# Eight head groups of a graph layer gathered from the input during table preparation, and the sums cleared by ScalarE and a DMA

## The chip, the cores and the metric

One Trainium2 chip, one core of it. The metric is the device time of one launch in microseconds (us).

## What is computed

A two-layer graph network over N = 12,500 nodes and E = 200,000 edges with 128 features, all float32. `src` and `dst` are the edges' ends, sorted by `dst`. Cut to what matters here:

```python
# layer 0
msg    = relu(concat(x[src], edge_attr) @ W_msg + b_msg)       # per edge
mean   = segment_sum(msg, dst) / max(counts, 1)                # per node
h      = concat(x, mean) @ W_upd + b_upd                       # then LayerNorm, relu, residual, LayerNorm -> x1
# layer 1
hW     = gelu(layer_norm(x1)) @ W_conv
agg    = segment_sum(hW[src] * dinv[src] * dinv[dst], dst)     # then an MLP, residual, LayerNorm -> out
```

Because `concat(x[src], edge) @ W_msg` is `(x @ W_msg[:128])[src] + edge @ W_msg[128:]`, the kernel can multiply x once for each node, keep the product as a table in DRAM, and gather rows of the table for each edge.

## The kernel before, in words

**Three stages.** A preparation builds `table0 = x @ wm[0] + b_msg` in DRAM and the index tables in SBUF. Then `together(0)` runs layer 0 and `together(1)` runs layer 1. Between stages all engines meet at a barrier (`sem.join()`).

**Preparation.** 25 batches (`BATCHES`) of 512 nodes, the first of 212. SyncE loads a batch of x (`load`, L310, six batches ahead, eight buffers), TensorE transposes it (`transpose_x`, L383), ScalarE copies the transpose out of PSUM (`copy_x`, L364), TensorE multiplies it by `wm[:, 0]` (`times_wm`, L391), VectorE adds the bias (`table_rows`, L462, four buffers `tb`), and SyncE stores it (`store`, L315). Eight batches are unrolled as a head, and beside them run the index tiles: `dst` and `src` come in as rows of 512 edges for a group (391 groups, `QUADS` = 4 blocks of up to 128 groups), are cast to float32 (`dst` by VectorE, L442; `src` by Pool, L331), transposed by TensorE (L412) and written by VectorE as `rel` and `srci` (L474). `EVAC` is the order of these eight tiles, of which `tiles_beside` gives each head step its share. After the head VectorE works out the flags that choose the path (`conditions`, L478 to L501; L483 and L484 copy `least` to `base_f` and `base_i`). ScalarE issues the loads of the late weights (`weights`, L369) in the head. Pool, after its cast, zeroes `row` (the counts, one partition of 12,564 floats, L334) and `sums` (128 x 12,564, L335), then masks the tail of `rel` (L338).

**Layer 0.** 391 groups of 512 edges (`GROUP`), in J = 4 columns of 128. The stages of a group k, each with its lag in steps: ScalarE issues the load of the edge features (`load_edges`, L605, lag -2, four buffers) and lays the indices of group k+6 (`lay_indices`, L612, which waits until the gather of the same slot eight groups earlier has landed); Pool gathers four columns, one indirect DMA of 128 rows each (`gather`, L590, eight slots in `got`, each waiting for the `add` eight groups back); TensorE transposes the edges (L725), ScalarE copies them (`copy_edges`, L715), TensorE multiplies them (`times_wm`, L732), VectorE adds the gathered rows (`add`, L774), ScalarE applies relu (L719), TensorE sums by segment with a one-hot matrix (`segment`, L752, L757), and VectorE adds the window to `sums` and `row` (`flush`, L783, L787). Each engine takes its stages in a fixed order within a step (`run_together`). From group 23 on, one column of one group in sixteen is fetched by SyncE as 128 single rows (`fetch_single`, L652, after the numbers `xs` have been loaded, L628 and L643) and copied by ScalarE (`put_half`). So Pool issues 391 x 4 - 23 = 1541 gathers in layer 0. Every sixteen steps a batch of nodes goes through its own stages (`node_stages_0`), beside the groups.

**Layer 1** gathers in the same way from `table1`, with its first gathers after layer 0's last batch of nodes and a barrier.

Of the kernel before, what the change touches and what calls it, by code (L numbers as in the profile page):

```python
# [25 lines left out]
F32 = mybir.dt.float32  # L26
# [27 lines left out]
AHEAD = 6  # L54
COLS = 4
# [107 lines left out]
def build(nc, x, src, dst, edge, Wm, bm, Wu, bu, gamma, beta, g1, b1ln, Wc, bconv, g2, b2ln, W1, b1, W2, b2, out):  # L163
    ctx = ExitStack()
    sp, pool, act, pe, dve = nc.sync, nc.gpsimd, nc.scalar, nc.tensor, nc.vector
    with ctx:
# [33 lines left out]
        xs = sb("xs", [1 + COLS, OWN_GROUPS, P], I32)  # L200
# [19 lines left out]
        one_eps = sb("one_eps", [P, 2])  # L220
        GA, BE, BCV, BU, BM, G1, B1 = range(7)
# [28 lines left out]
        with ExitStack() as ph:  # L250
# [11 lines left out]
            xT = sb("xT", [P, 2, J, P], F32, ph)  # L262
            tb = sb("tb", [P, 4, J, D], F32, ph)
# [12 lines left out]
            flag_ok, srcf_ok = sem("flag_ok"), sem("srcf_ok")  # L276
            x_in = [sem(f"x_in{s}") for s in range(8)]
# [17 lines left out]
            EVAC = [(w, q) for w in range(2) for q in range(QUADS)]  # L295

            def tiles_beside(t):


                return [n for n in range(2 * QUADS) if 2 + min(n, QUADS + (n - QUADS) // 2) == t]  # L300
# [3 lines left out]
            with nc.Block() as block:  # L304
# [17 lines left out]
                def _(_):  # L322
# [7 lines left out]
                    pool.wait_ge(ids_in[1], 16 * 4)  # L330
                    pool.tensor_copy(idf[:, 1, 0:QUADS - 1, :], ids[:, 1, 0:QUADS - 1, :]).then_inc(srcf_ok, 1)  # L331
                    pool.tensor_copy(idf[0:QROWS[-1], 1, QUADS - 1, :], ids[0:QROWS[-1], 1, QUADS - 1, :]
                                     ).then_inc(srcf_ok, 1)
                    pool.memset(row, 0.0).then_inc(zero_ok, 1)  # L334
                    pool.memset(sums[:], 0.0).then_inc(zero_ok, 1)  # L335
# [3 lines left out]
                                       pattern=[[0, J]], channel_multiplier=-1).then_inc(rel_ok, 1)  # L339

                @block.scalar
                def _(_):
# [4 lines left out]
                    whole = QUADS - 1  # L347
                    for w in range(2):
                        act.dma_start(ids[:, w, 0:whole, :], flat[w][0:whole * P * GROUP]
# [15 lines left out]

                    def weights(t):

                        for to, what in late[2 * (t - 2):2 * (t - 1)] if t >= 2 else []:
                            act.dma_start(to, what).then_inc(weights_in, 16)  # L369

                    st.run(act, BATCHES, [(0, copy_x)], beside=weights)

                @block.tensor
                def _(_):
                    pe.wait_ge(ident_ok, 2)
                    pe.wait_ge(early_in, 32)
# [18 lines left out]
                    def index_tiles(t):  # L395
                        for n in tiles_beside(t):
                            w, q = EVAC[n]
                            if w == 0:

                                pe.wait_ge(lobc_ok, q + 1)  # L400
                                if q >= 1:
                                    pe.wait_ge(small_ev, q)
# [1037 lines left out]
```

## Time and profile before

| what | value |
|---|---|
| median of 3 runs | 3886.8 us (3885.46 to 3889.01) |
| profiled execution, its own time | 3883.74 us |
| span of that execution, first to last instruction | 3879.8 us |
| mean granted TensorE clock | 0.698 |
| busy: PE, DVE, ACT, POOL | 2515.2, 1955.7, 1829.7, 2843.3 us |

The profiled execution's time is 3.94 us more than its span and 3.06 us less than the median. Times in the rows are us from the span's start unless marked ns. PE is TensorE's matmuls and transposes, DVE VectorE, ACT ScalarE, POOL GpSimd; a name with q (SPq, ACTq) is the issue of DMAs by that engine's queue. A granted clock of 1.00 is TensorE at its upper level (2.4 GHz) and 0.50 at its lower (1.2 GHz). An L number is a line of the kernel.

### The profile page before, as it was taken

To read this page: it belongs to the slowest core of one execution; us is meant where nothing else is said; L and a number is where in the kernel's file an instruction comes from. 1 tells how busy PE (TensorE), PEld (TensorE's weight loads), DVE (VectorE), ACT (ScalarE), POOL (GpSimd) and SP (SyncE) were. 2 spreads that over 40 slices of the span, in tenths; PEclk is the share of its full clock that TensorE was granted. 3 is DMA by queue.
4 is the path that set the end of the run, shared out by engine and by line. 5 is a ranking of instruction groups with operands and counts; after the bars stand their busy time and mean duration, and the time that the engine had idled before them with its cause. 6 is when DMAs were issued, how large, how long until landed. Compare 5 with 4: busy or idle time off the path is not lost. (4 is left out here: it accounts for less than half of the span.)

```text
span 3879.8 us, 104413 instructions
## 1 busy us (share of the span) xinstructions
PE 2515.2 (65%) x15247; PEld 2244.8 (58%) x15247; DVE 1955.7 (50%) x9756; ACT 1829.7 (47%) x10061; POOL 2843.3 (73%) x2999
## 2 busy tenths in 40 slices
PE   5777777767777776777665556556655655655655
PEld 5666666767666666666554445445544544544544
DVE  4445544554445444554354555555555555555552
ACT  2333333333333333333335665665665666666662
POOL 4777777777777777777747777777777777777774
PEclk7888877787877888878775555655555655655656
DMA  7444444344444444444642222222222222222221
GB/s 186 118 115 117 118 122 116 113 119 121 116 113 116 124 117 113 116 118 119 101 84 61 61 64 62 63 64 62 60 67 61 61 67 61 61 67 61 61 66 42
DMA packets 207403, 354.39 MB, mean 91 GB/s; under 512 B 78282, under 2 KB 86229, under 8 KB 206788
## 3 DMA queue, kind: packets, MB, share of 16 engines
q0 software_dynamic: 95552, 195.88, 20.1%
q10 hardware_dynamic: 58798, 104.82, 9.6%
q1 hardware_dynamic: 52438, 48.44, 4.8%
q14 instruction: 589, 4.83, 0.4%
q8 instruction: 26, 0.43, 0.1%
HBM read 323.28 MB, written 25.60 MB: 90 GB/s over the span
## 5 line engine op out<-in xcount | busy, mean ns | idle before, releaser
L590 POOL DMA_INDIRECT both_got<-table,both_idx x2986 | 2818.6, 944 | 983.1 <-issue 883.8
L752 PE MATMUL both_window<-both_hot,both_got 128*128 128x64 f32 x3128 | 690.9, 397 | 755.0 <-issue 443.4
L752 PEld LDWEIGHTS both_window<-both_hot,both_got 128*128 128x128 f32 x3128 | 643.1, 305 | 824.5 <-issue 534.9
L686 ACT COPY both_cols_t<-table_t 128x1 f32 x7680 | 819.0, 187 | 477.2 <-issue 476.2
L686 DVE COPY both_cols_t<-table_t 128x1 f32 x4608 | 553.1, 154 | 409.4 <-issue 408.5
L774 DVE TENSOR_TENSOR both_msg<-both_ps_p,both_got 128x512 f32<-128x512 f32 x391 | 270.0, 690 | 926.8 <-DMA both_got<-table,both_idx 730.1
L719 ACT ACTIVATE both_msg<-both_msg 128x512 f32<-128x512 f32 x391 | 246.1, 629 | 969.8 <-DVE both_msg L774 958.0
L752 PE MATMUL both_window<-both_hot,both_msg 128*128 128x64 f32 x3128 | 474.8, 303 | 304.9 <-DVE both_hot L763 151.5
L752 PEld LDWEIGHTS both_window<-both_hot,both_msg 128*128 128x128 f32 x3128 | 451.0, 222 | 340.2 <-DVE both_hot L763 168.6
L732 PE MATMUL both_ps_p<-wm,both_eaT 128*128 128x128 f32 x3128 | 509.5, 317 | 0.0
L732 PEld LDWEIGHTS both_ps_p<-wm,both_eaT 128*128 128x128 f32 x3128 | 478.1, 233 | 0.0
L725 PE MATMUL both_ps_e<-ident,both_ea 128*128 128x128 f32 x1564 | 306.3, 328 | 129.4 <-ACT both_eaT L715 108.6
L783 DVE TENSOR_TENSOR sums<-both_window,sums 128x64 f32 x782 | 174.3, 223 | 388.5 <-PE both_window L752 281.5
L763 DVE TENSOR_TENSOR both_hot<-rel,both_fixed 128x256 f32<-128x256 f32 x782 | 322.0, 412 | 75.5 <-issue 56.9
L725 PEld LDWEIGHTS both_ps_e<-ident,both_ea 128*128 128x128 f32 x1564 | 204.5, 164 | 160.3 <-ACT both_eaT L715 103.0
L715 ACT COPY both_eaT<-both_ps_e 128x512 f32<-128x512 f32 x391 | 226.7, 580 | 144.9 <-PE both_ps_e L725 143.4
L612 ACT COPY both_idx<-srci 128x4 int32 (+1 forms) x782 | 147.6, 190 | 86.8 <-issue 52.9
L868 ACT ACT_TABLE_LOAD x100 | 128.3, 1283 | 1.8
L1217 PE MATMUL both_ps_z<-both_w,both_fT 128*128 128x128 f32 (+1 forms) x800 | 126.5, 306 | 0.4 <-ACT both_fT L1206 0.4
L757 PE MATMUL both_window<-both_hot,ones_bf 128*1 128x64 bf16 x1564 | 114.8, 198 | 0.0
L1217 PEld LDWEIGHTS both_ps_z<-both_w,both_fT 128*128 128x128 f32 (+1 forms) x800 | 105.7, 203 | 14.1 <-issue 2.7
L956 PE MATMUL both_ps_t<-ones_row,both_cr 1*128 1x1 f32 (+1 forms) x200 | 49.5, 364 | 96.1 <-ACT both_cr L909 95.3
(138 smaller groups left out, 2059.9 us busy)
## 6 DMA issues: line engine op xcount, KB each, us to landing
both_ea<-in_edge_attr ACTq DMA_DIRECT2D x390, 256.0 KB
both_single<-table SPq DMA_DIRECT2D x5888, 0.5 KB
both_got<-table,both_idx POOLq DMA_INDIRECT x2986
xb<-in_x SPq DMA_DIRECT2D x24, 256.0 KB, 6.4
table<-tb SPq DMA_DIRECT2D x24, 256.0 KB, 3.8
both_xb<-in_x SPq DMA_DIRECT2D x24, 256.0 KB
x_dram<-both_x SPq DMA_DIRECT2D x24, 256.0 KB
table<-both_u SPq DMA_DIRECT2D x24, 256.0 KB
```

The lines of the kernel that those rows point to most:

```text
L590: pool.indirect_dma_start(out=got[:, s, j, :], out_offset=None, in_=table, in_offset=bass.IndirectOffsetOnAxis(ap=idx[:, s, j:j + 1], axis ...
L612: act.copy(idx[:, s, :], srci[:, bass.ds(se.item(i, k), 1), :].rearrange("p a j -> p (a j)")).then_inc(idx_ok, 1)
L686: copied = act.copy(to, row_of) if eng is act else dve.tensor_copy(to, row_of)
L715: act.copy(eaT[:, k % 2], ps_e[:]).then_inc(ea_c, 1)
L719: act.activation(msg[:, k % 4], msg[:, k % 4], ACT.Relu).then_inc(relu_ok, 1)
L725: last = pe.transpose(ps_e[:, j, :], ea[:, k % 4, j, :], ident[:])
L732: last = pe.matmul(ps_p[k % 2][:, j, :], eaT[:, k % 2, j, :], wm[:, 1, :], start=True, stop=True)
L752: last = pe.matmul(win_sum[k % 2], rows, hot[:, k % 4, j, :], start=(j == 0), stop=(j == J - 1))
L763: dve.tensor_tensor(hot[:, k % 4], spread(at, [P, J, WINDOW]), spread(win_at.unsqueeze(1), [P, J, WINDOW]), ALU.is_equal).then_inc(hot_ok, 1)
L774: dve.tensor_tensor(msg[:, k % 4], ps_p[k % 2][:], got[:, s], ALU.add).then_inc(add_ok, 1)
L783: dve.tensor_tensor(to, win_sum[k % 2], to, ALU.add).then_inc(flushed, 1)
L1217: last = pe.matmul(ps_o[0:part, j, :], fT[:, q, j, 0:part], w2[:, q, :], start=False, stop=(q == 3))
```

## The change

The indices of the first 128 groups are loaded first of all and turned into `srci` ahead of the rest. With them Pool, during the preparation, gathers the rows of x itself (not of the table, which is not there yet) for groups 0 to 7: 32 indirect DMAs into the eight slots of `got`, which therefore lives across stages. In layer 0 those eight groups take no gather: TensorE transposes the raw rows, ScalarE copies them, TensorE multiplies them by `wm[:, 0]` and accumulates onto the edge product, and VectorE adds only the bias. The bank for the raw transposes is that of `h`, which the first batch of nodes takes over. Pool zeroes nothing any more: ScalarE clears 512 columns of `sums` per batch of the preparation, and at the end a DMA copies a cleared row of `sums` into `row`. ScalarE also casts the rest of `src`. The index tile of the first 128 groups leaves `EVAC`. To make room, `xs`, `xT` and `tb` share one buffer.

```diff
+HEAD = SLOTS
+ZERO = 512
...
-            EVAC = [(w, q) for w in range(2) for q in range(QUADS)]
+            EVAC = [(w, q) for w in range(2) for q in range(w, QUADS)]
...  (Pool, preparation)
-                    pool.wait_ge(ids_in[1], 16 * 4)
-                    pool.tensor_copy(idf[:, 1, 0:QUADS - 1, :], ids[:, 1, 0:QUADS - 1, :]).then_inc(srcf_ok, 1)
-                    pool.tensor_copy(idf[0:QROWS[-1], 1, QUADS - 1, :], ids[0:QROWS[-1], 1, QUADS - 1, :]
-                                     ).then_inc(srcf_ok, 1)
-                    pool.memset(row, 0.0).then_inc(zero_ok, 1)
-                    pool.memset(sums[:], 0.0).then_inc(zero_ok, 1)
+                    pool.wait_ge(first_ok, 1)
+                    for g in range(HEAD):
+                        for j in range(J):
+                            pool.indirect_dma_start(
+                                out=got[:, g, j, :], out_offset=None, in_=x,
+                                in_offset=bass.IndirectOffsetOnAxis(ap=srci[:, g, j:j + 1], axis=0)
+                            ).then_inc(head_in[g], 16)
                     pool.wait_ge(rel_ok, 1)
...
+                    for g in range(HEAD):
+                        pool.wait_ge(head_in[g], 16 * J)
+                    nums = [s.num for s in head_in]
+                    pool.dma_reset(range(min(nums), max(nums) + 1))
...  (ScalarE, preparation)
+                    act.dma_start(ids[:, 1, 0, :], src[0:P * GROUP].rearrange("(g e) -> g e", e=GROUP)).then_inc(first_in, 16)
...
+                        act.copy(to, spread(nil[:], [P, ZERO if is_loop(i) or k < SUMS // ZERO else SUMS - k * ZERO])
+                                 ).then_inc(zero_ok, 1)
...
+                        if t == 4:
+                            act.wait_ge(ids_in[1], 16 * 4)
+                            act.copy(idf[:, 1, 1:whole, :], ids[:, 1, 1:whole, :]).then_inc(srcf_ok, 1)
+                            act.copy(idf[0:QROWS[-1], 1, whole, :], ids[0:QROWS[-1], 1, whole, :]).then_inc(srcf_ok, 1)
...
-                    st.run(act, BATCHES, [(0, copy_x)], beside=weights)
+                    act.wait_ge(const_ok, 10)
+                    st.run(act, BATCHES, [(0, copy_x), (0, clear_sums)], beside=weights)
+                    act.wait_ge(zero_ok, BATCHES)
+                    act.dma_start(row, sums[0:1, :]).then_inc(row_in, 16)
+                    act.wait_ge(row_in, 16)
...  (TensorE and VectorE, preparation)
+                    pe.wait_ge(first_f, 1)
+                    first = idf[:, 1, 0, :].rearrange("g (p j) -> g j p", j=J)
+                    for j in range(J):
+                        last = pe.transpose(ps_s[:, j * P:(j + 1) * P], first[:, j, :], ident[:])
+                    last.then_inc(first_t, 1)
...
+                    dve.wait_ge(first_in, 16)
+                    dve.tensor_copy(idf[:, 1, 0, :], ids[:, 1, 0, :]).then_inc(first_f, 1)
+                    dve.wait_ge(first_t, 1)
+                    dve.tensor_copy(srci[:, 0:P, :].rearrange("p g j -> p j g"), ps_s[:].rearrange("p (j g) -> p j g", j=J)
+                                    ).then_inc(first_ok, 1)
...  (layer 0)
+            def transpose_raw(i, k):
+                if not is_head(i, k):
+                    return
+                se.reuse(pe, raw_c, i, k, 1)
+                for j in range(J):
+                    last = pe.transpose(raw_bank[:, j, :], got[:, k, j, :], ident[:])
+                last.then_inc(raw_t, 1)
+
+            def copy_raw(i, k):
+                if not is_head(i, k):
+                    return
+                se.reuse(act, pre_ok, i, k, 2)
+                act.wait_ge(raw_t, k + 1)
+                act.copy(rawT[:, k % 2], raw_bank[:]).then_inc(raw_c, 1)
...
+                if raw_bank is not None and k < HEAD:
+                    return 0
...
+                if head:
+                    pe.wait_ge(raw_c, k + 1)
+                for j in range(J):
+                    last = pe.matmul(ps_p[k % 2][:, j, :], eaT[:, k % 2, j, :], wm[:, 1, :], start=True, stop=not head)
+                    if head:
+                        last = pe.matmul(ps_p[k % 2][:, j, :], rawT[:, k % 2, j, :], wm[:, 0, :], start=False, stop=True)
...
-                          "act": [(-2, load_edges), (-AHEAD, lay_indices), (0, copy_edges), (1, relu)],
-                          "pe": [(0, transpose_edges), (1, times_wm), (2, segment)],
+                          "act": [(-2, load_edges), (-AHEAD, lay_indices), (0, copy_raw), (0, copy_edges), (1, relu)],
+                          "pe": [(0, transpose_raw), (0, transpose_edges), (1, times_wm), (2, segment)],
```

## Rows read from the trace of the kernel before

**Rows 1.** The page's group of the gathers: count, busy, mean ns, idle before.

```profile
L590 POOL DMA_INDIRECT both_got<-table,both_idx x2986 | 2818.6, 944 | 983.1 <-issue 883.8
```

**Rows 2.** Pool in order of time: start, us, instruction [idle before <-releaser].

```profile
72.64 1.12 POOL L590 DMA_INDIRECT both_got<-table,both_idx  x1 [32.81 <-ACT both_idx L612]
...
1995.37 0.94 POOL L590 DMA_INDIRECT both_got<-table,both_idx  x1 [0.30 <-issue]
2036.84 0.94 POOL L590 DMA_INDIRECT both_got<-table,both_idx  x1 [40.52 <-ACT both_idx L612]
```

**Rows 3.** All engines in order of time, preparation, 29 to 43 us.

```profile
29.00 10.56 POOL L335 MEMSET sums<- 128x12564 f32 x1
...
32.45 7.33 DVE L483 COPY base_f<-least 1x391 f32<-1x391 f32 x1
...
39.71 0.34 DVE L484 CAST base_i<-least 1x391 int32<-1x391 f32 x1
...
42.23 1.29 DVE L462 TENSOR_TENSOR tb<-ps_m,bcv 128x512 f32<-128x512 f32 x2 [0.53 <-issue]
```

**Rows 4.** VectorE at the start of the preparation, in order of time.

```profile
9.47 0.96 DVE L442 CAST idf<-ids 128x1536 f32<-128x1536 int32 x1 [6.79 <-DMA ids<-in_dst]
```

**Rows 5.** The loop of the preparation in order of time, one step.

```profile
58.07 1.06 PE L391 MATMUL ps_m<-wm,xT 128*128 128x128 f32 x8
58.27 0.58 ACT L364 COPY xT<-ps_x 128x512 f32<-128x512 f32 x1 [0.74 <-PE ps_x L383]
...
59.40 1.06 PE L391 MATMUL ps_m<-wm,xT 128*128 128x128 f32 x8
```

**Rows 6.** Line L947, a strided copy: count, duration ns min/median/max, first and last.

```profile
L947 ACT COPY both_aS<-sums x24: 566/1108/1110, 125.5 to 1955.5; 128x512 f32 x21, 128x512 f32<-128x512 f32 x2, 128x212 f32<-128x212 f32 x1
```

**Rows 7.** Busy time by stretch, with granted clock (PEclk), DMA share and GB/s last.

```profile
50.00:58.00 8.00, 8.00 (x75) 8.00 (x74) 4.17 (x7) 3.51 (x6) 0.00 (x0) 1.00 0.83 282
...
92.00:100.00 8.00, 6.82 (x36) 6.39 (x36) 2.67 (x7) 3.11 (x8) 6.14 (x7) 0.50 0.52 147
```

**Rows 8.** Line L874 beside Pool's gathers: count, duration ns min/median/max.

```profile
L874 DVE TENSOR_SCALAR both_nrm<-both_z,both_n_mv,both_n_rs x88: 328/344/568, 2108.0 to 3656.7; 128x128 f32<-128x128 f32 x84, 53x128 f32<-53x128 f32 x4
```

**Rows 9.** The end of the preparation on ScalarE, in order of time.

```profile
64.98 0.59 ACT L364 COPY xT<-ps_x 128x512 f32<-128x512 f32 x1 [0.80 <-PE ps_x L383]
...
71.49 0.19 ACT L612 COPY both_idx<-srci 128x4 int32<-128x4 int32 x1 [5.93 <-PEq L189]
```

**Rows 10.** The page's DMA issues: count, KB each, median us from issue to landing.

```profile
table<-tb SPq DMA_DIRECT2D x24, 256.0 KB, 3.8
```

**Rows 11.** The start of layer 0, all engines in order of time.

```profile
74.48 1.11 PE L725 MATMUL both_ps_e<-ident,both_ea 128*128 128x128 f32 x4 [7.55 <-DMA both_ea<-in_edge_attr]
...
83.06 1.12 PE L725 MATMUL both_ps_e<-ident,both_ea 128*128 128x128 f32 x4 [3.91 <-DMA both_ea<-in_edge_attr]
...
91.69 0.69 DVE L774 TENSOR_TENSOR both_msg<-both_ps_p,both_got 128x512 f32<-128x512 f32 x1 [18.85 <-DMA both_got<-table,both_idx]
...
92.95 0.18 ACT L612 COPY both_idx<-srci 128x4 int32<-128x4 int32 x1
```

**Rows 12.** SyncE's wait for the numbers `xs`: total, times, longest.

```profile
SPq L645 <- DMA xs<-in_src: 17.8, 1, 17.8
```

**Rows 13.** TensorE in layer 0, one period at the lower clock, one at the upper.

```profile
95.36 1.11 PE L725 MATMUL both_ps_e<-ident,both_ea 128*128 128x128 f32 x4
...
97.97 1.81 PE L752 MATMUL both_window<-both_hot,both_msg 128*128 128x64 f32 x8
...
100.01 1.12 PE L725 MATMUL both_ps_e<-ident,both_ea 128*128 128x128 f32 x4
...
104.36 0.66 PE L725 MATMUL both_ps_e<-ident,both_ea 128*128 128x128 f32 x4
...
106.89 0.66 PE L725 MATMUL both_ps_e<-ident,both_ea 128*128 128x128 f32 x4
```

**Rows 14.** SyncE's fetches of single rows, from 96.7 us.

```profile
96.71 53.18 SPq L652 DMA_DIRECT2D both_single<-table  x104
```

More of the change, by code:

```diff
@@ L199, in build @@
         row = table_t[0:1, :]
-        xs = sb("xs", [1 + COLS, OWN_GROUPS, P], I32)
+        shared = sb("shared", [P, OWN_GROUPS * P], I32)
+        xs = shared[0:1 + COLS, :].rearrange("a (m r) -> a m r", r=P)
         rel = sb("rel", [P, GROUPS, J])
@@ L220, in build @@
         one_eps = sb("one_eps", [P, 2])
+        nil = sb("nil", [P, 1])
+        got = sb("got", [P, SLOTS, J, D])
         GA, BE, BCV, BU, BM, G1, B1 = range(7)
@@ L276, in build @@
             flag_ok, srcf_ok = sem("flag_ok"), sem("srcf_ok")
+            first_in, first_f, first_t, first_ok = sem("first_in"), sem("first_f"), sem("first_t"), sem("first_ok")
+            head_in, row_in = [sem(f"head_in{g}") for g in range(HEAD)], sem("row_in")
             x_in = [sem(f"x_in{s}") for s in range(8)]
@@ L507, in build, with edge_stages @@
             sem.join()
-        def edge_stages(layer, ph, sem, se, win_at, own=None, by_sp=False):
+        def edge_stages(layer, ph, sem, se, win_at, own=None, by_sp=False, raw_bank=None):
             L = sem.name
@@ L551, in edge_stages, with is_head @@
                 numbers_in = sem("numbers_in")
+            if raw_bank is not None:
+                rawT = sb(L + "rawT", [P, 2, J, P], F32, ph)
+                raw_t, raw_c = sem("raw_t"), sem("raw_c")
+            def is_head(i, k):
+                return raw_bank is not None and not is_loop(i) and k < HEAD
+            def transpose_raw(i, k):
[11 more added lines that the diff above has]
+                act.copy(rawT[:, k % 2], raw_bank[:]).then_inc(raw_c, 1)
             def has_single(k):
@@ L608, in lay_indices @@
                 s = k % SLOTS
-                if not se.first(i, k, SLOTS):
+                if not se.first(i, k, SLOTS) and (is_loop(i) or landed(i, k - SLOTS) > 0):
                     after(act, turn_act, got_in[s], landed(i, k - SLOTS))
@@ L767, in add @@
                 s = k % SLOTS
-                dve.wait_ge(got_in[s], landed(i, k))
+                if not is_head(i, k):
+                    dve.wait_ge(got_in[s], landed(i, k))
                 if has_single(k):
@@ L773, in add @@
                 se.reuse(dve, seg_ok, i, k, 4)
-                dve.tensor_tensor(msg[:, k % 4], ps_p[k % 2][:], got[:, s], ALU.add).then_inc(add_ok, 1)
+                rows = spread(bcv[:, BM:BM + 1, :], [P, J, D]) if is_head(i, k) else got[:, s]
+                dve.tensor_tensor(msg[:, k % 4], ps_p[k % 2][:], rows, ALU.add).then_inc(add_ok, 1)
             def flush(i, k):
@@ L804, in edge_stages @@
                                  (-1, lambda i, k: put_half(1, i, k))] + stages["act"]
-            return stages, gathers_end, flushed, counted, seg_ok, numbers_in if by_sp else None
+            return stages, gathers_end, flushed, counted, seg_ok, numbers_in if by_sp else None, \
+                raw_c if raw_bank is not None else None
         def normalise(ph, sem, n):
@@ L928, in product_x @@
                 st.reuse(pe, c["u"], i, k, 1)
+                if raw_c is not None and not is_loop(i) and k == 0:
+                    pe.wait_ge(raw_c, HEAD)
                 for j in range(J):
@@ L1304, in together @@
                 nodes, ended, weights, weights_ready = node_part(layer, ph, sem, st, summed, vector_at, flushed,
-                                                                     layer == 0, own)
+                                                                     layer == 0, own, bank, raw_c)
                 with nc.Block() as block:
```

37 lines of the change are left out of this document (22 added, 15 removed).

## The prediction, made before the change had run

> **What bounds the kernel now.** I read the page's groups first. Pool's gathers have more busy time than any other group, and the idle time before them is nearly all "issue" [rows 1]: Pool sits between two gathers without waiting for anyone. So the second view is Pool alone in order of time. Layer 0 has 1541 gathers (391 x 4 - 23), the first at 72.64 and the last at 1995.37 [rows 2]. That is 1922.73 / 1540 = 1.2485 us from start to start, the 0.94 of a gather and 0.30 of issue. A single wait of some length would spoil that quotient, so there is none: **from its first gather to its last, layer 0 is Pool's issue rate and nothing else.** What follows (the last batch of nodes, the barrier, 41.47 us to layer 1's first gather) hangs on Pool's last gather, and layer 1 starts when that is done. Hence three things decide: when layer 0 starts, when Pool can start inside it, and how many gathers it issues.
>
> The third view is the preparation in order of time. It has no gather, Pool is idle for 32.81 us before layer 0, and the reader is to look for what holds the chain of table batches. One place stands out: VectorE's copy L483 takes 7.33 us where the cast after it, of the same 391 elements, takes 0.34. It ends when Pool's clearing of `sums` ends (29.00 + 10.56 = 39.56), and the table's next bias add waits for it until 42.23 [rows 3]. Later the loop is TensorE's: the products of two batches start 59.40 - 58.07 = 1.33 us apart, with ScalarE busy for 0.58 of it and idle for 0.74 [rows 5].
>
> **The change, part by part.**
>
> *Gathers taken out of layer 0.* 32 x 1.2485 = 39.95 us off Pool's stream: -39.95.
>
> *The same gathers in the preparation.* They need the first 128 groups' indices: a load, a cast, four transposes and a copy. VectorE idles for 6.79 us until 9.47 [rows 4], where its part (a third of the cast L442, 0.32, and a copy of about one us) fits. With Pool starting at 10 to 13, its 32 gathers end by 53, and the stage ends past 60. They cost 0, under the table batches; without that cover each us late would be a us of layer 0's start. In bandwidth: 64 KB per 1.2485 us is 52 GB/s on top of 282 GB/s at a DMA share of 0.83 [rows 7]; full would be about 340, the sum is 334. Close, but only while both run. I take 0 and keep up to 4 us for the range.
>
> *The clearing of sums leaves Pool.* The stall goes: 7.33 - 0.34 = 6.99 us, -6.99, as all that follows in that chain moves with it. One rule of the Trainium skill bears on whether it really goes (SBUF — State Buffer, "Who interferes with whom"): a VectorE copy in a two-port mode and a GpSimd instruction exclude each other for the whole instruction. The stall above agrees with it. It speaks against the change too, as gathers now run where the clearing was: by it L483 and L484 could each wait for a gather, 2 x 0.94 = 1.9 us. Whatever rule holds, the row nearest is VectorE's L874 among gathers: median 344 ns, longest 568 [rows 8], so 0.22 us at most. I cost it at 0, and 1.9 would not leave the range.
>
> *Load order.* 256 KB of `src` go ahead of `dst`. At 282 GB/s [rows 7] that is 0.9 us later for `dst`, on which VectorE's chain waits [rows 4]: +0.9. One index tile less after it and the cast of `src` on ScalarE, which Pool did before, I put at 0 together: each is one or two us beside other work, and opposite in sign.
>
> *Clearing by ScalarE.* 25 contiguous copies of 512 columns; L364 is of that size and takes 0.58. The loop's period of 1.33 has 0.74 idle on ScalarE [rows 5], so it fits with 0.16 to spare: 0. The other bound is a strided copy of the same size, 1.108 [rows 6]: 0.58 + 1.11 - 1.33 = 0.36 over, in 17 steps 6.1 us. The clear writes contiguously, so I take 0.
>
> *The row by DMA.* ScalarE issues it after its last clear, about 65.6 + 0.6 + 0.3 = 66.5 in the old times; the next stage begins at 71.49 [rows 9], held by the stores of the last table batches, which take 3.8 each [rows 10]. If 50 KB of one partition land as fast, it is hidden: 0. The other bound is the slowest load in the trace, the numbers of 12 KB in 4-byte pieces, 17.8 us of waiting [rows 12]: +12.8. It is one contiguous run, nearer to a store: 0.
>
> Preparation: -6.99 + 0.9 = **-6.1**.
>
> *Where Pool now waits.* This is the price. Pool's first gather of layer 0 is group 8's, in the slot of group 0, so it waits for `add` of group 0, and its indices are laid behind group 0's relu on ScalarE. Counted from the stage's start (71.49, rows 9): the first edges are there at +3.0 and are transposed by +4.1 [rows 11]. Then TensorE runs, at the lower clock, the raw transposes of group 1, the edge transposes of group 1 and the doubled products of group 0. One pair (transposes and products) is 97.97 - 95.36 = 2.61 [rows 13], so 2 x 2.61 = 5.2, and about 0.5 for a copy in between: +9.8. The add takes 0.69, ready at +10.5. From the end of an add to the end of the index copy it was 93.13 - 92.38 = 0.75 [rows 11]. Pool starts at +11.3. Before it started at +1.15 (72.64): **+10.1**.
>
> *The next seven.* Group 9's gather needs the add of group 1, and so on, while Pool takes 4 x 1.2485 = 4.99 us per group. With the raw pair a head group costs TensorE 2.53 + 1.33 = 3.86 us at the upper clock (the period of rows 13 and a preparation step, which is the same pair, of rows 5), and 4.65 + 2.61 = 7.26 at the lower. At the upper clock Pool never waits. At the lower from end to end it would wait 6 x 2.27 = 13.6 (the first two adds are only 5.2 apart). Before, TensorE had 0.50 in 92 to 100 [rows 7] and was at the upper clock by 104.36 [rows 13], 11 us after the group work took up. From +3 on it is nearly always busy now, so the upper clock should be there by +15, ahead of the third add: 0, with 13.6 for the range.
>
> Sum: -39.95 - 6.1 + 10.1 = **-35.9**. The span goes from 3879.8 to 3843.9, the execution's time from 3883.74 to 3847.8, and against the median, which is 3.06 higher, to **3850.9 us**.
>
> *After the head.* Groups from 8 on take 2.53 to 4.65 us against Pool's 4.99, so the pipeline catches up. SyncE's single rows start when `xs` is in and were issued by 149.89, +78.4 [rows 14]. Group 23 needed them at about +116 before and needs them at +11.3 + 16 x 4.99 = +91 now. That still fits, and Pool has eight slots (some 35 us) before it would feel it. 0.
>
> **The rivals.**
>
> A. *The head groups gate Pool.* The lower clock lasts, or edges come late: the third edge load's transposes came only at 83.06, while the numbers were loading [rows 11, 12]. For it: such a load is issued at the same place. Against: Pool's own gathers, which shared the queues, are gone there. Price up to 13.6: 3855 to 3865. Chance 0.13.
>
> B. *The preparation does not get shorter.* ScalarE's clears come out at the strided price (+6.1), or the row's DMA is what the barrier waits for (up to +12.8), or the port stall comes back a gather at a time (1.9). For it: only 0.16 us of slack per step. 3854 to 3864. Chance 0.13.
>
> C. *The other side: edge loads starve.* If each head group's edges took as long as the third did, 83.06 - 72.5 = 10.6 us, Pool would wait 7 x (10.6 - 4.99) = 39.3, and the time would be 3890, a little slower; from 10.1 us per group on the gain is gone, from 11.2 on it is over 0.2% slower. Against: that load is slow beside the number load only, which is over after 17.8 us [rows 12], before the third head group. Chance 0.03.
>
> D. *The change does nothing*, because something else paces layer 0 at nearly Pool's rate. Against: TensorE is busy 6.82 of 8 us at the lower clock while it works off a backlog at 4.65 per group [rows 7, 13], under Pool's 4.99, but not by much. 3880 to 3887. Chance 0.02.
>
> **How the numbers follow.** The forecast as worked out has 0.69, its own range being 3845 to 3857. The low end takes in a preparation shorter by 3 more (the tile less, and an upper clock kept where the stall now breaks it) and a first add 3 to 5 earlier: 3842. The high end reaches through most of A and B: 3866. A measurement of this kernel can tell about 0.2%, 7.8 us, from no change. Faster by more than that: the forecast, A and B, with most of their tails, 0.94. Same: D and a part of C, 0.03. Slower: the rest and the unforeseen, 0.03.
>
> **What would show it.** Pool has 1509 gathers in layer 0 and 1.2485 us between them; 32 more stand between about 10 and 53 us. L483 takes well under 1 us. Layer 0 starts near 65.4, Pool's first gather in it near 76.7, and the last near 1959.5. ScalarE's clears take 0.58. Wrong would be: a gap of several us between Pool's gathers of groups 8 to 16 (A, C), steps of 1.7 us in the preparation's loop or a wait of ScalarE for the row (B), or a longer spacing of gathers in the whole of layer 0 (D).

## The result, and the profile after

The changed kernel takes 3851.8 us (median of 4 runs, 3849.38 to 3853.94) against 3887.84 us (median of 4, 3885.46 to 3889.01): ratio 0.9908, 95% interval 0.9891 to 0.9925, so 0.9% faster. 3850.9 was forecast, 3842 to 3866 as range. The median is where it was forecast, but not every term is, as the profile shows. The profiled execution has a span of 3852.1 us where the sum had 3843.9. Its layer 0 starts at 69.49 us and not at 65.4, Pool's first gather in it comes at 80.18 and not at 76.7, and its last at 1969.50 and not at 1959.5.

The page first. It answers to [rows 1] and [rows 10]: 2954 + 32 gathers make the 2986 of before, at the same 944 ns, and a table store now takes 5.3 us to land and not 3.8.

```profile
L656 POOL DMA_INDIRECT got<-table,both_idx x2954 | 2788.2, 944 | 975.9 <-issue 863.0
...
table<-shared SPq DMA_DIRECT2D x24, 256.0 KB, 5.3
```

Pool in order of time in the changed kernel (start, us, instruction, idle before it), against [rows 2]:

```profile
8.54 1.10 POOL L340 DMA_INDIRECT got<-in_x,srci  x1 [6.46 <-DVE srci L481]
...
48.43 0.94 POOL L340 DMA_INDIRECT got<-in_x,srci  x1 [0.30 <-issue]
...
80.18 0.94 POOL L656 DMA_INDIRECT got<-table,both_idx  x1 [30.59 <-ACT both_idx L678]
...
88.91 0.94 POOL L656 DMA_INDIRECT got<-table,both_idx  x1 [0.30 <-issue]
96.82 0.94 POOL L656 DMA_INDIRECT got<-table,both_idx  x1 [6.96 <-ACT both_idx L678]
...
1969.50 0.94 POOL L656 DMA_INDIRECT got<-table,both_idx  x1 [0.30 <-issue]
2008.96 0.94 POOL L656 DMA_INDIRECT got<-table,both_idx  x1 [38.52 <-ACT both_idx L678]
```

The 32 head gathers are over by 49.4 us. Pool's 1509 gathers of layer 0 run without a gap but one: eight are issued (groups 8 and 9), then Pool waits 6.66 us longer than usual before group 10. (1969.50 - 80.18 - 6.66) / 1508 is 1.2485 us again.

The preparation, all engines in order of time, against [rows 3, 5, 9]:

```profile
14.04 1.71 PE L417 MATMUL ps_x<-ident,xb 53*128 53x53 f32 x8 [6.87 <-DMA bcv<-in_L_gnn_b_msg]
...
14.79 1.28 ACT L377 ACT_TABLE_LOAD   x1 [14.65 <-PE ps_x L417]
...
33.95 1.67 POOL L340 DMA_INDIRECT got<-in_x,srci  x1 [0.31 <-issue]
...
34.72 0.34 DVE L525 COPY base_f<-least 1x391 f32<-1x391 f32 x1
...
40.95 1.06 PE L425 MATMUL ps_m<-wm,shared 128*128 128x128 f32 x8
41.15 0.58 ACT L377 COPY shared<-ps_x 128x512 f32<-128x512 f32 x1 [0.23 <-PE ps_x L417]
...
41.63 0.62 ACT L383 COPY sums<-nil 128x512 f32 x1
...
42.28 1.06 PE L425 MATMUL ps_m<-wm,shared 128*128 128x128 f32 x8
...
50.32 0.69 DVE L504 TENSOR_TENSOR shared<-ps_m,bcv 128x512 f32<-128x512 f32 x1 [2.24 <-DMA table<-shared]
...
61.12 0.86 ACTq L399 DMA_DIRECT2D table_t<-sums  x1
...
62.02 0.69 DVE L504 TENSOR_TENSOR shared<-ps_m,bcv 128x512 f32<-128x512 f32 x1 [0.30 <-PE ps_m L425]
...
69.49 0.19 ACT L678 COPY both_idx<-srci 128x4 int32<-128x4 int32 x1 [8.39 <-PEq L191]
```

Read it for what was forecast: the copy that took 7.33 us takes 0.34, a clear takes 0.62 and the step of the loop is still 42.28 - 40.95 = 1.33. Then read what was not: the last bias add ends at 62.71, 4.8 us earlier than before (67.51), but layer 0 starts only 2.0 earlier. In between something takes 6.8 us where it took 4.0. And at 50.32 VectorE waits for a store of the table, which it did once for 0.86 us before. (L525 and L526 are the copies L483 and L484 of before, L504 is the bias add.)

TensorE and one add of VectorE in the head of layer 0 (in order of time), which say why Pool waited, against [rows 11, 13]:

```profile
79.96 0.66 PE L791 MATMUL both_ps_e<-ident,both_ea 128*128 128x128 f32 x4 [1.63 <-DMA both_ea<-in_edge_attr]
...
90.50 1.12 PE L791 MATMUL both_ps_e<-ident,both_ea 128*128 128x128 f32 x4 [6.47 <-DMA both_ea<-in_edge_attr]
...
94.58 0.69 DVE L847 TENSOR_TENSOR both_msg<-both_ps_p,bcv 128x512 f32<-128x512 f32 x1 [10.32 <-PE both_ps_p L803]
...
96.02 0.60 PE L791 MATMUL both_ps_e<-ident,both_ea 128*128 128x128 f32 x4
...
98.44 0.69 DVE L847 TENSOR_TENSOR both_msg<-both_ps_p,bcv 128x512 f32<-128x512 f32 x1 [2.04 <-PE both_ps_p L803]
...
99.87 0.60 PE L791 MATMUL both_ps_e<-ident,both_ea 128*128 128x128 f32 x4
```

The fourth edge load, of group 3, was late. In a step TensorE transposes group 3's edges before it multiplies group 2's, so group 2's add came late, and with it the release of Pool's group 10. The gap also cost the clock: four transposes took 0.60 to 0.66 before and after, and 1.12 at 90.50, so TensorE was back at its lower level. From the transposes to the add it is 94.58 - 90.50 = 4.08 us there and 98.44 - 96.02 = 2.42 one head group later, at the upper level. So some 1.7 of the 6.66 us are the clock, and the rest is the late load. Once the edges are there, a head group takes 99.87 - 96.02 = 3.85 us.

### The profile page after: what moved, and what is told of

Its sections match the earlier page's. It is cut to its first block and busy times, and to the rows that moved or that the text cites. A ratio compares the mean times of both kernels' runs of the same rounds, so it can differ in the third digit from the quotient of the medians.

```text
span 3852.1 us, 104652 instructions
## 1 busy us (share of the span) xinstructions
PE 2515.0 (65%) x15343; PEld 2247.4 (58%) x15343; DVE 1952.1 (51%) x9758; ACT 1843.3 (48%) x10096; POOL 2821.1 (73%) x2995
## 5 line engine op out<-in xcount | busy, mean ns | idle before, releaser
L656 POOL DMA_INDIRECT got<-table,both_idx x2954 | 2788.2, 944 | 975.9 <-issue 863.0
L823 PE MATMUL both_window<-both_hot,got 128*128 128x64 f32 x3128 | 692.4, 398 | 722.3 <-issue 415.9
L823 PEld LDWEIGHTS both_window<-both_hot,got 128*128 128x128 f32 x3128 | 646.3, 306 | 790.0 <-issue 506.0
L847 DVE TENSOR_TENSOR both_msg<-both_ps_p,got 128x512 f32<-128x512 f32 x383 | 264.1, 690 | 861.6 <-DMA got<-table,both_idx 656.4
L1032 PE MATMUL both_ps_t<-ones_row,both_cr 1*128 1x1 f32 (+1 forms) x200 | 49.5, 364 | 90.1 <-ACT both_cr L983 89.2
```

The costliest lines, as they stand in the source:

```text
L656: pool.indirect_dma_start(out=got[:, s, j, :], out_offset=None, in_=table, in_offset=bass.IndirectOffsetOnAxis(ap=idx[:, s, j:j + 1], axis ...
L823: last = pe.matmul(win_sum[k % 2], rows, hot[:, k % 4, j, :], start=(j == 0), stop=(j == J - 1))
L847: dve.tensor_tensor(msg[:, k % 4], ps_p[k % 2][:], rows, ALU.add).then_inc(add_ok, 1)
```

## The experiments

Ten edits and a repeat of the changed kernel. Columns: the median, and the ratio to the kernel before as it ran on the same chip (its medians there were 3883.9 to 3887.8 us); from the profile when layer 0 starts (ScalarE's first index copy), when Pool's first gather there starts after that, Pool's extra waits inside layer 0 (sum of start-to-start beyond 1.2485 us), and the time from Pool's last gather of layer 0 to its first of layer 1.

| kernel | median us | ratio (95%) | layer 0 starts | first gather | extra waits | tail |
|---|---|---|---|---|---|---|
| before | 3887.8 | 1 | 71.49 | +1.15 | 0 | 41.47 |
| changed | 3851.8 | 0.9908 (0.9891 to 0.9925) | 69.49 | +10.69 | 6.66 | 39.46 |
| changed, again | 3854.0 | 0.9915 (0.9896 to 0.9934) | 67.00 | +10.40 | 5.35 | 47.92 |
| before, clear after flags | 3872.9 | 0.9970 (0.9959 to 0.9981) | 61.16 | +1.14 | 0 | 38.44 |
| clearing alone | 3876.4 | 0.9973 (0.9963 to 0.9984) | 65.62 | +1.14 | 0 | 38.88 |
| no head groups | 3879.4 | 0.9982 (0.9973 to 0.9992) | 66.42 | +1.14 | 0 | 39.89 |
| 6 head groups | 3851.4 | 0.9909 (0.9893 to 0.9926) | 66.31 | +2.48 | 3.69 | 41.75 |
| row by Pool | 3852.1 | 0.9908 (0.9892 to 0.9925) | 65.26 | +10.32 | 2.62 | 44.05 |
| numbers split | 3848.8 | 0.9899 (0.9883 to 0.9916) | 67.20 | +10.98 | 0 | 40.39 |
| row by Pool, numbers split | 3845.4 | 0.9898 (0.9882 to 0.9915) | 65.28 | +10.19 | 0 | 39.68 |
| the same, 6 head groups | 3847.3 | 0.9898 (0.9878 to 0.9917) | 64.05 | +2.47 | 0 | 40.44 |
| Pool clears | 3858.0 | 0.9931 (0.9914 to 0.9949) | 72.56 | +11.21 | 5.61 | 40.87 |
| numbers twice | 3859.5 | 0.9931 (0.9909 to 0.9952) | 68.03 | +11.53 | 14.23 | 40.29 |

One thing does not show in the columns. In three of the profiles (row by Pool, numbers split, and the last kernel with 6 head groups) Pool's gathers stand 1.2499 to 1.2500 us apart all through layer 0, and not 1.2485 to 1.2488 as in the others. No single gap is longer; over 1500 gathers it is 2.1 to 2.3 us, and in layer 1 the spacing is 1.250 again. Both spacings occur on the same chip. What sets it is not shown. Where a time below is 2 to 5 us longer than its steps say, this has to be counted.

**The stall alone: the kernel before, with Pool's clearing of the sums moved behind the flags.**

```diff
-                    pool.memset(sums[:], 0.0).then_inc(zero_ok, 1)
                     pool.wait_ge(rel_ok, 1)
...
+                    pool.wait_ge(flag_ok, 9)
+                    pool.memset(sums[:], 0.0).then_inc(zero_ok, 1)
```

> The kernel before, with one thing moved: Pool clears the sums only after VectorE has worked out the flags. My account: the copy L483 falls from 7.33 to about 0.34 us, the clear (10.56) runs beside the loop of the table and ends well before the stage does, and layer 0 starts 7 us earlier: ratio 0.998, about 3881 us. Rival (the 7 us are taken back by what comes after, since the loop is limited by its transfers and not by VectorE): the copy is short, but layer 0 starts less than 3 us earlier.

Measured: 3872.9 us, 0.9970 (0.9959 to 0.9981), 8 us less than expected. In order of time, the two instructions that collided before:

```profile
32.02 0.34 DVE L484 COPY base_f<-least 1x391 f32<-1x391 f32 x1
...
34.36 10.58 POOL L340 MEMSET sums<- 128x12564 f32 x1 [1.92 <-DVE choice L502]
```

The copy is short, and layer 0 starts 10.3 us earlier, 3.3 more than the stall was worth by itself. On that chip the medians fell by 13.4 us; the other 3 match the tail, 38.44 us here against 41.47, which varies from profile to profile. Where the 3.3 come from is seen in the kernel before, behind the stall:

```profile
43.07 2.04 PE L391 MATMUL ps_m<-wm,xT 128*128 128x128 f32 x8 [6.97 <-DVE tb L462]
...
50.09 1.06 PE L391 MATMUL ps_m<-wm,xT 128*128 128x128 f32 x8
```

The same eight products take 2.04 us at the lower clock and 1.06 at the upper. The bias adds from 45.15 to 49.86 stand 2.56 and 2.15 us apart in place of 1.33, and at 49.86 the table is 10.4 us behind the edited kernel, where at the stall's end (42.23 against 34.83) it was 7.4. In the edited kernel the stretch of the loop reads (length and busy PE, PEld, DVE, ACT, POOL, then granted clock, DMA share, GB/s):

```profile
36.00:50.00 14.00, 14.00 (x129) 14.00 (x128) 7.04 (x11) 5.85 (x10) 8.94 (x1) 1.00 1.00 349
```

TensorE is busy in every us at the upper clock, where before it sat out the stall and had the lower clock behind it. The stall cost its 7 us and the clock after it. This one-line change also shows what the clearing alone was worth: by the start of layer 0 more than ScalarE's version brings (10.3 us against 5.9 and 5.1 below); the intervals of the ratios overlap.

**ScalarE's clearing alone, and the same with the first block of indices ahead.** The first of the two takes out of the changed kernel the head groups and the early block (the loads, the casts and `EVAC` are those of the kernel before again), the second only the head groups. The diff is the second's, cut.

```diff
-HEAD = SLOTS
+HEAD = 0
...
```

> The changed kernel without its head groups and without the first block of indices ahead of the rest: what is left is ScalarE's clearing, its cast of src and the copy of the row by DMA. My account: the stall is gone (-7), the row's copy beside the last table stores costs about 2, the table starts at 12 us as before: layer 0 starts 4 to 5 us earlier than before, ratio 0.9988, about 3883 us. Rival (ScalarE's clears slow the table): the step of the loop is longer than 1.33 us where no store is waited for, and layer 0 starts no earlier.

> The changed kernel with the number of head groups set to 0: the first block of indices still goes ahead, but all 1541 gathers stand in layer 0. My account: the early block costs 2 us at the start (first product at 16.5 us and not at 13.6), and without gathers in the preparation the stores of the table are not waited for, which gives up to 3 us back; layer 0 starts 67 to 69 us into the span, Pool's first gather 1.15 later, ratio 0.9988 to 0.9995, 3882 to 3885 us. Rival (the change's gain is mostly in the preparation): under 3870 us.

Measured: 3876.4 us (0.9973) and 3879.4 us (0.9982). Layer 0 starts at 65.62 and 66.42: 5.9 and 5.1 us earlier than before, each about a us earlier than expected, and the times are 3 to 7 us below what was expected. In the first, the last bias add ends 1.7 us later than with Pool clearing behind the flags (58.93 against 57.19), and the barrier comes 6.7 us after it, not 4.0: the same 2.7 us more as in the changed kernel. The early block costs 0.8. ScalarE's clears do not lengthen the loop's step. The 1.7 us are there before the loop: the second bias add starts at 19.54 us against 18.07. One likely cause stands in the rows. Before, ScalarE loaded its table while it had nothing to do:

```profile
5.23 1.28 ACT L364 ACT_TABLE_LOAD   x1 [5.10 <-issue]
```

In the two kernels here, as in the changed one, this load of 1.28 us comes behind the first transposes (at 14.79 above); why it moved is not shown. From the first transposes to the first product it is 16.48 - 14.04 = 2.44 us in the changed kernel and 13.58 - 11.96 = 1.62 before. The second batch's products then take 1.91 us without the early block, at the lower clock, where they take 1.07 with Pool clearing behind the flags. That these two make up the 1.7 is not shown by a run. So five to six us, about what the preparation was forecast to bring, are there without the head groups, and less of them with the head groups' gathers beside the table.

**The row by Pool.** Who holds the end of the preparation?

```diff
+                    pool.memset(row, 0.0).then_inc(row_in, 1)
                     pool.wait_ge(rel_ok, 1)
...
-                    act.dma_start(row, sums[0:1, :]).then_inc(row_in, 16)
-                    act.wait_ge(row_in, 16)
```

> The changed kernel, but Pool zeroes the row after its 32 gathers (10.6 us, from about 49.5 to 60) and the DMA that copies the row at the end is gone. My account: that DMA shares its time with the last three table stores and holds them back; without it the last store lands about 2 us earlier and layer 0 starts near 67.5 us, not 69.5: about 3849.8 us. Rival (the late stores are due to the store traffic itself): layer 0 still starts near 69.5, no change.

Measured: 3852.1 us, no different from the changed kernel within the spread. The profile separates them. SyncE's wait for the last store of the table (us in total, times, longest), first in the changed kernel, then without the row's DMA:

```profile
SPq L326 <- DMA table<-shared: 3.7, 1, 3.7
```

```profile
SPq L326 <- DMA table<-shared: 0.6, 1, 0.6
```

It is 3.6 or 3.7 in each of the seven profiles with the row's DMA and 0.6 to 1.1 in those without. So the 49 KB of one partition cost about 3 us, and the later landing of the last table store accounts for them. That they go together is shown; what in the transfer is slow is not, nor when ScalarE's own wait for the row ended. Layer 0 starts at 65.26 (65.28 in the kernel with both edits). In this execution the gain did not reach the end: the start is 4.2 us earlier and the extra wait 4.0 shorter, but Pool's spacing of 1.2500 us took back 2.3 in layer 0 and about as much in layer 1, and the tail was 44.05, 4.6 longer.

**The load of the numbers split.** SyncE loads 3072 indices in pieces of 4 bytes at the start of layer 0. Here it loads 384 of them first and the rest later.

```diff
+EARLY_M = 3
+LATE_AT = 8
...
                 if layer == 0 and not is_loop(i) and k + SHIFT == PACE:
-                    numbers(sp, 0, 0, PACE - 1 - SHIFT)
+                    numbers(sp, 0, 0, PACE - 1 - SHIFT, 0, EARLY_M)
                     sp.wait_ge(numbers_in, 16)
+                if layer == 0 and not is_loop(i) and k + SHIFT == PACE + LATE_AT:
+                    numbers(sp, 0, 0, PACE - 1 - SHIFT, EARLY_M, OWN_GROUPS)
+                if layer == 0 and not is_loop(i) and k + SHIFT == 2 * PACE:
+                    sp.wait_ge(numbers_in, 32)
...
```

> The changed kernel, but SyncE's load of the numbers at the start of layer 0 brings only those of groups 7, 23 and 39 (384 pieces of 4 bytes and not 3072) and the rest 64 row fetches later. My account: the fourth edge load, whose transposes came at 90.5 us, was held up by the 3072 pieces; without them it is there in time, Pool's gap of 6.96 us before group 10 falls below 1 us, and the kernel gains 6 to 7 us: about 3845 us. Rival (the gap comes from TensorE's doubled work at the lower clock): the gap stays at 5 us or more and the time within 1.5 us of 3852.

Measured: 3848.8 us (3844.05 to 3852.21), and Pool has no extra wait at all. That is 3 us less than the changed kernel where 6 to 7 were expected; in the profile Pool's last gather of layer 0 comes 6.3 us earlier (1963.16 against 1969.50), with 2.2 taken back by the spacing of 1.2500. The DMA over 24 us from the start of layer 0, in 40 slices, of the changed kernel and then of this one (busy tenths of the engines, then GB/s):

```profile
DMA  0045998999999779899999998069993347989751
GB/s 0 0 61 140 341 369 321 84 6 18 63 18 14 0 0 7 8 8 56 62 31 31 48 17 31 0 20 34 24 27 17 20 41 116 355 301 328 287 205 62
```

```profile
DMA  0079996227400000029314884414459231299040
GB/s 0 0 102 328 365 311 205 2 44 205 188 0 0 15 1 2 0 50 300 104 41 116 82 331 178 113 41 123 55 189 327 75 80 28 84 150 370 30 110 1
```

In the first the DMA engines are at seven to nine tenths for most of 15 us and move at most 63 GB/s: while the 4-byte pieces go through, a load of 256 KB waits with them. In the second that stretch is gone, and the edges of every head group are there in time. TensorE takes its edge transposes at an even pace (start, us):

```profile
76.17 0.60 PE L797 MATMUL both_ps_e<-ident,both_ea 128*128 128x128 f32 x4
...
80.03 0.60 PE L797 MATMUL both_ps_e<-ident,both_ea 128*128 128x128 f32 x4
...
83.89 0.60 PE L797 MATMUL both_ps_e<-ident,both_ea 128*128 128x128 f32 x4
```

That is 3.86 us a head group, the very figure of the forecast.

**The numbers loaded twice.**

```diff
                     numbers(sp, 0, 0, PACE - 1 - SHIFT)
-                    sp.wait_ge(numbers_in, 16)
+                    numbers(sp, 1, 0, PACE - 1 - SHIFT)
+                    sp.wait_ge(numbers_in, 32)
...
```

> The changed kernel with the load of the numbers issued twice (the second into a row that is written again later): 6144 pieces of 4 bytes at the start of layer 0. My account (the pieces hold up the edge loads): the wait of Pool for the third head group, 6.66 us with one load and 0 with an eighth of it, grows by about the time of one more load, 15 to 19 us: Pool's extra waits are 20 us or more and the time 3865 to 3875 us. Rival (the edges are late for another reason): extra waits of 5 to 8 us, time as the changed kernel's.

Measured: 3859.5 us, extra waits of 14.23 us in three places (4.65, 5.75 and 3.83). The direction holds, the size does not: 20 was expected, and the time is below the range given. SyncE was 14 us over the issue of the two loads, so the second came behind much of the first. That edges passed in between is likely, but not shown:

```profile
68.58 14.06 SPq L694 DMA_DIRECT2D shared<-in_src  x2
104.88 3.24 SPq L719 DMA_DIRECT2D both_single<-table  x8
```

With an eighth of the pieces first Pool's extra waits are 0 in all three profiles; with all of them they are 6.66, 5.35, 2.62 and 5.61 in the four with eight head groups, and with twice as many 14.23. So the wait comes with the pieces, and its length varies by 4 us between executions. The three places are ahead of groups 9, 12 and 14, so each is a wait for a head group's add.

**Six head groups in place of eight.**

```diff
-HEAD = SLOTS
+HEAD = 6
```

> The changed kernel with 6 head groups in place of 8. 24 gathers leave layer 0 (-29.96 us), and Pool can start with groups 6 and 7 at once (+1.15 after the stage's start, not +10.7), so that the add of group 0 is there when group 8's turn comes at +11.1. If the wait for the third head group (add of group 2 at +26) stays, Pool waits for it about 5 us: net against the changed kernel +9.98 - 9.5 - 1 = about 0, within 1.5 us of it, 3850 to 3853 us. Rival (every head group is worth its four gathers, 4.99 us): 3861 to 3862 us.

Measured: 3851.4 us, against 3851.8 with eight. Pool starts at +2.48, with groups 6 and 7 (their indices are laid in ScalarE's first steps, so +2.5 and not +1.15), and waits 3.69. The last two head groups are worth nothing here: what they take off Pool's stream it spends waiting for the first add.

**Both edits.** The two of above together, with eight head groups and then with six.

> The changed kernel with both: the row zeroed by Pool after its gathers, and the load of the numbers split. If the two causes are separate and both on the path, their gains add: 8 to 9 us less than the changed kernel, 3843 us, ratio 0.9885. If one takes the other's place, no better than the better of the two alone.

> The kernel with the row zeroed by Pool and the numbers split, now with 6 head groups: the extra load on the preparation's transfers is a quarter less, and Pool starts at +2.5 us in layer 0 and not at +10.2. 8 gathers more there (+9.98), 7.7 earlier: +2.3 in layer 0, up to 2 less in the preparation: about the same as with 8, 3845 to 3848 us. Rival (eight head groups are worth more than six once the wait is gone): 3 us or more slower than with 8.

Measured: 3845.4 us (3842.37 to 3850.39) and 3847.3 us (3845.45 to 3849.47). The first has the lowest median of all, 6.4 us under the changed kernel's, 8 to 9 having been expected. By the ratios, each against the kernel before on its own chip, it is 0.9898 against 0.9908, some 4 us. Its interval against before, 0.9882 to 0.9915, overlaps the changed kernel's, so that it is faster rests on the profile: start 4.2 us earlier (1.7 against the repeat), no extra waits. With 6 head groups the profile's last gather of layer 0 comes 3.2 us later than with 8 (1961.35 against 1958.11), of which 2.1 are the spacing; the last two head groups are worth about 1 us.

**Pool clears after its gathers.**

```diff
+                    pool.memset(row, 0.0).then_inc(zero_ok, 1)
+                    pool.memset(sums[:], 0.0).then_inc(zero_ok, 1)
                     pool.wait_ge(rel_ok, 1)
...
-                    st.run(act, BATCHES, [(0, copy_x), (0, clear_sums)], beside=weights)
+                    st.run(act, BATCHES, [(0, copy_x)], beside=weights)
```

> The changed kernel, but Pool clears row and sums itself after its 32 gathers, and ScalarE clears nothing. My account: Pool's work then ends at 49.5 + 10.6 + 10.6 = 70.7 us, after the last table store, and sets the start of layer 0: near 73.5 us and not 69.5, 4 us slower than the changed kernel, 3855 to 3857 us. VectorE's flags come before the clearing, so the copy L483 stays short. Rival (Pool's gathers and clears in the preparation are hidden whatever their length): no change or 2 us faster, as the row's DMA is gone.

Measured: 3858.0 us (0.9931), layer 0 from 72.56, 3.1 us later than in the changed kernel and 5.6 later than in its repeat. Pool in order of time:

```profile
48.39 0.94 POOL L340 DMA_INDIRECT got<-in_x,srci  x1 [0.31 <-issue]
49.33 10.57 POOL L344 MEMSET table_t<- 1x12564 f32 x1
59.85 10.56 POOL L345 MEMSET sums<- 128x12564 f32 x1
70.38 0.18 POOL L348 TENSOR_SCALAR_AFFINE_SELECT rel<-rel 128x4 f32<-128x4 f32 x1
```

So the head gathers are free only because the clearing left Pool: with both, Pool is what the barrier waits for. A row of one partition costs it as much as all 128. Not tried is the cheaper form beside the head groups: Pool clearing only `sums`, from about 49.5 to 60, and another engine the row.

**The changed kernel again.**

> The changed kernel once more, for a second profile of the same code: how much of the two missed steps is scatter. If layer 0 starts again near 69.5 us and Pool waits 6.7 us at group 10, both are properties of the kernel; the kernel with the numbers split has the same preparation and started layer 0 at 67.2, so I expect 66 to 69.5 here and a wait of 4 to 7 us.

Measured: 3854.0 us. Layer 0 from 67.00, an extra wait of 5.35 in the same place, before group 10. Of the preparation's shortfall some 2.5 us are scatter. The tail was 47.92 here, the longest of the thirteen profiles. In the first 10 us behind Pool's last gather TensorE was busy for 9.5 us with 93 instructions at a granted clock of 1.00 in the changed kernel, and here for 10.0 us with 69 at 0.68:

```profile
1969.00:1979.00 10.00, 9.50 (x93) 8.93 (x91) 4.95 (x15) 5.65 (x10) 1.14 (x2) 1.00 0.17 54
```

```profile
1965.00:1975.00 10.00, 10.00 (x69) 9.51 (x68) 5.25 (x17) 4.91 (x8) 1.06 (x2) 0.68 0.27 83
```

So a part of this tail is the clock.

## Why the prediction was right, and where it was not

Right, by the profiles:

- **The bound and the main term.** Layer 0 is Pool's issue rate, 1.2485 us for each of 1509 gathers, after as before (1.2500 in three of the edited kernels' profiles). 32 fewer are 39.95 us.
- **The price of the first group.** Pool starts at +10.69 (10.40 in the repeat) where +11.3 was worked out. That it comes so near is in part luck, as two misses cancel. TensorE had the upper clock from 76.8, seven us into its work, and not after eleven, so the add of group 0 ended at +9.1 and not at +10.5. And from the end of the index copy (79.37) to Pool's first gather it is 0.8 us, which the sum left out.
- **The pace of a head group** at the upper clock, 3.86 us, and the head gathers' place, 8.5 to 49.4 where 10 to 53 was said.
- **Clears and the port.** 0.62 a clear in an unchanged step of 1.33; the copies L525 and L526 take 0.34 each among gathers. That agrees with VectorE's L874 [rows 8] and not with the 0.94 us of waiting each that the prediction had worked out from the exclusive lock (SBUF — State Buffer in the Trainium skill, "Who interferes with whom"). That lock is borne out for the clear: with the clear moved behind the flags the copy takes 0.34 and not 7.33. Among gathers it was Pool that took longer: the gather at 33.95, beside VectorE's L523, L525 and L526, took 1.67 us and not 0.94, and 1.67 to 2.51 in each of the nine profiles with head groups.

Wrong were two terms of the sum, and one figure that was taken as fixed.

**"Preparation: -6.1"** measured -2.0 in the profile, and -4.5, -4.3 and -3.5 in the three others with the same preparation (the repeat, the numbers split, the numbers twice). The experiments take it apart at the start of layer 0, by one profile each:

- The stall was put at 6.99; it is worth 10.3, as the clock drop behind it goes too.
- ScalarE's clearing and cast were put at 0; they cost 1.7 (last add at 58.93 against 57.19), not in the loop's step, where rival B looked for it, but before the loop.
- The row by DMA was put at 0; it costs 2.7 at the barrier, through the last store.
- The load order was put at 0.9 and is worth 0.8, although `dst` is cast at 11.33 instead of 9.47 and TensorE starts at 14.04 instead of 11.96.
- The bandwidth of the gathers was put at 0 with up to 4 in reserve; the last add ends 0.5 to 3.0 us later than without them (60.2, 60.4, 61.2 and 62.7 against 59.7).

That is -10.3 + 1.7 + 2.7 + 0.8 + 3.0 = -2.1 for the profile. The last of these had its estimate wrong. VectorE waits 8.17 us in nine places for stores of the table, against 0.86 in one before and 2.65 in four without head groups. The sum of 334 GB/s against 340 looked like room. It was none, because 282 GB/s was the rate of a stretch in which less was moved than the loop can ask for: one load and one store of 256 KB in a step of 1.33 us are 394 GB/s, and 52 more are 446. The stretch from 46 to 52 us, in the kernel with the clear moved behind the flags and then in the changed kernel:

```profile
46.00:52.00 6.00, 6.00 (x56) 6.00 (x55) 3.21 (x5) 2.44 (x5) 0.00 (x0) 1.00 1.04 395
```

```profile
46.00:52.00 6.00, 4.17 (x35) 3.75 (x34) 1.42 (x3) 3.55 (x7) 2.97 (x4) 1.00 1.05 403
```

Without head groups the transfers keep up at 395 GB/s and TensorE is busy throughout; with them they move 403 and TensorE is busy for 4.17 of 6 us. With 6 head groups, whose gathers end at about 40 us, the last add comes at 59.5 and 60.0, as without any. So the price lies in the gathers that run beside the full loop. Rival B named the row's DMA and its two ends, 0 and 12.8; the measured 2.7 lies between them.

**"The next seven ... 0"** measured 6.66 and 5.35. The step that failed is that the edges of every head group would be there in time, and rival A named it: "edges come late". The reason for 0 was the upper clock by +15; it came at +7 and was lost again while TensorE waited for the edges, so the third add was not made at it. That is 1.7 of the 6.66 us. Rival A's argument against, that Pool's gathers are gone from the queues there, was beside the point. The 4-byte pieces do it alone, as the split shows (0) and the double load (14.23). Rival C's argument against, that the number load is over before the third head group, did not hold either: the wait for it ended 20.5 us into the stage, and TensorE was ready for the edges in question at 84.0, 14.5 us into it.

**The tail of 41.47 us** was carried over as a constant. In thirteen profiles it lies between 38.4 and 47.9. It was 39.46 in the changed kernel's, which gave back 2.0. That is within the scatter of the same kernel, 39.46 to 47.92 in its two profiles.

Added up for the profile: +4.1 (preparation) + 6.7 (third head group) - 0.6 (first add) - 2.0 (tail) = +8.2, which is 3852.1 - 3843.9. The execution's own times fell by 3883.74 - 3853.94 = 29.8 and not by 35.9. The medians fell by 36.0, 6.2 more: the profiled execution of the kernel before was 4.1 us faster than its median (3887.84), and that of the changed kernel 2.1 slower than its own. In the repeat, on another chip, the medians fell by 29.9 (3883.91 to 3854.03), and the ratio of 0.9915 is a fall of 33. So the gain is 30 to 36 us, the sum had 35.9 with two terms wrong by 4.1 and 6.7, and that the median met the forecast within 1 us is luck.

Rival C (edges starve in every head group) and rival D (no effect) did not come. C's mechanism is the one that acted, in one group and not in seven.

## What to carry to other kernels

When one engine's issue rate is the bound, moving its work to a stage where it idles is worth its full count; then ask what it waits for in its place, because here the last two of eight moved groups bought next to nothing. Give a stage's start to the transfers that its first steps need: a load in 4-byte pieces, seven eighths of which could come later, held up a 256 KB load. Price room in bandwidth by what the loop asks for at its full pace, and not by the mean of a stretch. And look for the cheapest form of each part: by the start of the next stage, putting one clear behind the flags brought more (10.3 us) than giving it to another engine with a DMA at the end (5.9).

## What the runs showed of the hardware

- While 3072 pieces of 4 bytes go through, the DMA engines are at seven to nine tenths for most of 15 us and move 0 to 63 GB/s, other queues' loads included.
- A DMA of 49 KB within one partition goes with a wait for the last 256 KB store of 3.6 to 3.7 us in seven profiles, and 0.6 to 1.1 in the six without it.
- Pool's clear of one partition of 12,564 floats takes 10.57 us, that of 128 partitions 10.56.
- Indirect DMAs of 128 rows stand 1.2485 to 1.2488 us apart in ten profiles and 1.2499 to 1.2500 in three, all through a layer.
- The gather that ran beside VectorE's L523, L525 and L526 (a sum of two SBUF tiles and two copies between SBUF tiles) took 1.67 to 2.51 us and not 0.94; the copies took 0.34.
- ScalarE's table load takes 1.28 us. At 5.23 us nothing waited for it; at 14.79 the first copy did, and the first product with it.
- TensorE went to the upper clock seven us after it took up the head of layer 0 in the changed kernel (69.70 to 76.8), and 11 us after it took up work at 93.18 in the kernel before. After a wait of 6.47 us it was at the lower clock again.
